# Full attention: exponentials over three banks in two slots, values of four heads issued together

## The edit

The 1024 banks of the full attention are counted through, and three successive banks make a triple, so that a triple crosses the bounds of steps. Six PSUM banks are two slots of a triple. ScalarE has one instruction for a triple (1536 columns, or 1024 where VectorE has the third bank), 342 in all. The values of all four heads of a step are issued together, two steps after it. The ring has eight triples, 24 banks, the eighth in room that is freed by keeping only two blocks of the attention's output and of its turned form. The vector chains are 69 as before, now in the third bank of a triple. The causal attention keeps its code.

```diff
+LATE_FULL = 2
+TRIPLE = 3
+RING_TRIPLES = 8
...
+BANKS = HG * len(STEPS[1])
+TRIPLES = -(-BANKS // TRIPLE)
...
+def last_reader(k):
+    return (TRIPLE * (k - RING_TRIPLES) + TRIPLE - 1) // HG
+
+def triples_at(p):
+    return [k for k in range(TRIPLES) if TRIPLE * k // HG == p]
...
-            chosen.append(st)
+            chosen.append(-(-HG * st // TRIPLE))
...
+            def full_exps():
+                s = attn[1]
+                for k in range(TRIPLES):
...
+                    if last_reader(k) >= 0:
+                        act.wait_ge(s["v1"], last_reader(k) + 1)
...
+                    heads = 2 if k in SHARED[1] else len(banks_of(k))
+                    act.wait_ge(s["sc"], k + 1)
+                    act.activation(full_probs(k, slice(0, heads)), ps[:, TRIPLE * (k % 2):TRIPLE * (k % 2) + heads, :],
+                                   ACT.Exp, scale=SCALE).then_inc(s["ex"], 1)
...
-                        dve.wait_ge(s["sc"], 2 * st + 2)
-                        dve.tensor_scalar(a, ps[:, 2 * ((2 * st + 1) % SLOTS) + 1, :], SCALE * LOG2E, EXP_LOW,
+                        dve.wait_ge(s["sc"], st + 1 if n else 2 * st + 2)
+                        bank = TRIPLE * (st % 2) + 2 if n else 2 * ((2 * st + 1) % SLOTS) + 1
+                        dve.tensor_scalar(a, ps[:, bank, :], SCALE * LOG2E, EXP_LOW,
...
-                            if st - 2 + PASS_AT[k] == p:
+                            if (TRIPLE * st // HG if n else st) - 2 + PASS_AT[k] == p:
...
+                def triple_scores(k):
+                    if k >= 2:
+                        pe.wait_ge(s["ex"], k - 1)
+                        if k - 2 in SHARED[1]:
+                            pe.wait_ge(s["cl"], shared_no(1, k - 2) + 1)
...
+                    for bank in banks_of(k):
...
+                        rows = slice(HALF * (h % 2), HALF * (h % 2) + depth)
+                        ins = pe.matmul(ps[:, TRIPLE * (k % 2) + bank % TRIPLE, :], ka[rows, i, h // 2, P * t:P * (t + 1)],
+                                        qa[rows, q % Q_RING, h // 2, :], start=True, stop=True)
+                    ins.then_inc(s["sc"], 1)
...
                 for p in range(NS + LOGITS_AT[n] + 1):
-                    if p + LAG < NS:
+                    ahead = triples_at(p + LAG)
+                    if n:
+                        for k in ahead[:1]:
+                            triple_scores(k)
+                    elif p + LAG < NS:
                         scores(p + LAG, 0)
-                    if p < NS:
+                    if n == 0 and p < NS:
                         values(p, 0)
                     for st in late_at(n, p):
+                        if n:
+                            values(st, 0)
                         values(st, 1)
-                    if p + LAG < NS:
+                    if n:
+                        for k in ahead[1:]:
+                            triple_scores(k)
+                    elif p + LAG < NS:
                         scores(p + LAG, 1)
```

More of the change, by code:

```diff
@@ L93, with banks_of, triple_of @@
 FIRST = [[min(st for st, step in enumerate(steps) if step[0] == q) for q in range(len(SEGS))] for steps in STEPS]
+BANKS = HG * len(STEPS[1])
+TRIPLES = -(-BANKS // TRIPLE)
+def banks_of(k):
+    return range(TRIPLE * k, min(TRIPLE * (k + 1), BANKS))
+def triple_of(st):
+    return (HG * st + HG - 1) // TRIPLE
+def last_reader(k):
+    return (TRIPLE * (k - RING_TRIPLES) + TRIPLE - 1) // HG
+def triples_at(p):
+    return [k for k in range(TRIPLES) if TRIPLE * k // HG == p]
 def vector_steps(n):
@@ L120, in late @@
     since = st - FIRST[0][len(SEGS) - GROUPS]
-    return min(LATE[n] if n else max(0, min(LATE[1], since // 2)), (left + 1) // 2)
+    return min(LATE_FULL if n else max(0, min(LATE[1], since // 2)), (left + 1) // 2)
 def late_at(n, p):
@@ L166, in hybrid_kernel @@
         zx = sb("zx", [P, TILES, ROW])
-        zT = sb("zT", [P, N_TOK])
-        att = zT[:, :].rearrange("p (t d) -> p t d", d=D)
+        turned = sb("turned", [P, N_TOK + 3 * BLK])
+        zT = turned[:, 0:N_TOK]
         ident = sb("ident", [P, P])
@@ L183, in hybrid_kernel, with turned_at @@
         tmp = sb("tmp", [P, TILES])
-        out_room = sb("out_room", [P, 3 * BLK])
-        o_sb = out_room[:, 0:2 * BLK].rearrange("p (r n) -> p r n", n=BLK)
-        attT = out_room[:, 2 * BLK:3 * BLK]
+        out_room = turned[:, N_TOK:N_TOK + 3 * BLK]
+        o_sb = out_room[:, BLK:3 * BLK].rearrange("p (r n) -> p r n", n=BLK)
+        spare = turned[:, 2 * BLK:5 * BLK].rearrange("p (r n) -> p r n", n=BLK)
+        def turned_at(b):
+            return slice(BLK * (b % 2), BLK * (b % 2 + 1))
         temps = sb("temps", [P, TEMPS, BLK])
@@ L194, in hybrid_kernel, with full_probs @@
                  ring[:, RING0 * 2 * BLK:].rearrange("p (r j n) -> p r j n", j=2, n=BLK)]
+        def full_probs(k, banks):
+            if k % RING_TRIPLES < RING_TRIPLES - 1:
+                at = TRIPLE * (k % RING_TRIPLES) * BLK
+                return ring[:, at:at + TRIPLE * BLK].rearrange("p (r n) -> p r n", n=BLK)[:, banks, :]
+            return spare[:, banks, :]
         ring1 = ring[:, RING0 * 2 * BLK:].bitcast(BF16)
@@ L505, in attention_loads @@
                     for q in range(Q_RING, len(SEGS)):
-                        sp.wait_ge(attn[1]["sc"], 2 * LAST[1][q - Q_RING] + 2)
+                        sp.wait_ge(attn[1]["sc"], triple_of(LAST[1][q - Q_RING]) + 1)
                         load_queries(1, q)
@@ L609, in load_upper @@
                         pool.wait_ge(s_stored[k], 16 * EXPERTS)
-                pool.wait_ge(attn[n]["sc"], 2 * LAST[n][GROUPS * (NBLK - 1) + i] + 2)
+                last = LAST[n][GROUPS * (NBLK - 1) + i]
+                pool.wait_ge(attn[n]["sc"], triple_of(last) + 1 if n else 2 * last + 2)
                 for e in (2 * i, 2 * i + 1):
@@ L690, in add_bias @@
                     pool.wait_ge(s_z[2], b + 1)
-                    pool.wait_ge(attn[1]["ex"], 20 + 24 * b)
+                    pool.wait_ge(attn[1]["ex"], 13 + 16 * b)
                     pool.tensor_tensor(x[:, ts, :], x[:, ts, :],
@@ L749, in last_copy_for_second, with causal_exps @@
                 act.copy(z_second[:, :, Z0:ROW], zx[:, TPB * b:TPB * (b + 1), Z0:ROW]).then_inc(s_copied, 1)
[L751 to L755, removed]
+            def causal_exps():
+                s = attn[0]
+                for st, (q, t, w) in enumerate(STEPS[0]):
+                    if st in SECOND_AT[0]:
+                        second_exp(0, SECOND_AT[0].index(st))
                     for pr in range(2):
@@ L762, in attention_exps @@
                             act.wait_ge(s[("v0", "v1")[pr]], st - depth + 1)
[L763 to L767, removed]
+                        heads = 1 if pr == 1 and st in SHARED[0] else 2
                         act.wait_ge(s["sc"], idx + 1)
@@ L770, in attention_exps @@
                                        ps[:, 2 * slot:2 * slot + heads, 0:w], ACT.Exp, scale=SCALE).then_inc(s["ex"], 1)
+            def full_exps():
+                s = attn[1]
+                for k in range(TRIPLES):
+                    for st in SECOND_AT[1]:
+                        if TRIPLE * k // HG >= st > TRIPLE * (k - 1) // HG:
+                            second_exp(1, SECOND_AT[1].index(st))
+                    if last_reader(k) >= 0:
+                        act.wait_ge(s["v1"], last_reader(k) + 1)
+                    for g in range(NBLK):
+                        if k == (3, 4, 6, 7)[g]:
+                            for side in range(2):
+                                act.wait_ge(rows_w[side][g], 2 * 3 * 16)
+                    heads = 2 if k in SHARED[1] else len(banks_of(k))
+                    act.wait_ge(s["sc"], k + 1)
+                    act.activation(full_probs(k, slice(0, heads)), ps[:, TRIPLE * (k % 2):TRIPLE * (k % 2) + heads, :],
+                                   ACT.Exp, scale=SCALE).then_inc(s["ex"], 1)
             def ffn_act(n):
@@ L795, in _ @@
             act.copy(bias[:, :], ps[:, 5, 0:D]).then_inc(s_bbc, 1)
-            attention_exps(0)
+            causal_exps()
             ffn_act(0)
             qkv_copies()
-            attention_exps(1)
+            full_exps()
             ffn_act(1)
@@ L935, in attention_vector @@
                 s, NS = attn[n], len(STEPS[n])
-                dst = (x if n == 0 else att)[:, :, :].rearrange("p t (g j d) -> p t g j d", g=GROUPS, j=HG)
+                dst = (x[:, :, :] if n == 0 else zT[:, 0:2 * BLK].rearrange("p (t d) -> p t d", d=D)).rearrange(
+                    "p t (g j d) -> p t g j d", g=GROUPS, j=HG)
                 def evict(q):
@@ L959, in normalise @@
                     else:
-                        dve.tensor_tensor(dst[:, ts, i, :, :], o[:, :, :, 0:HD], r, ALU.mult).then_inc(s["on"], 1)
+                        at = slice(TPB * (b % 2), TPB * (b % 2 + 1))
+                        dve.tensor_tensor(dst[:, at, i, :, :], o[:, :, :, 0:HD], r, ALU.mult).then_inc(s["on"], 1)
```

(96 more changed lines are left out.)

## What the kernel has to compute

```python
x = x + _L0_attn_a_ref(_layernorm(x))          # causal
x = x + _L0_ffn_ref(_layernorm(x), ...)
x = x + _L0_attn_b_ref(_layernorm(x), ...)     # full
x = x + _L0_ffn_ref(_layernorm(x), ...)

# inside the full attention
attn = jnp.einsum('bhnd,bhmd->bhnm', q * scale, k)
attn = jax.nn.softmax(attn, axis=-1)
out = jnp.einsum('bhnm,bhmd->bhnd', attn, v)
```

## Where the time went without the edit

| | before |
|---|---|
| median of 3 runs | 1078.04 us (1076.0 to 1079.06) |
| the profiled execution, its span | 1080.84 us, 1078.6 us |
| PE, ACT, DVE busy | 933.5 us (87%), 818.2 us (76%), 692.5 us (64%) |
| chain that ended last | PE 63%, DVE 12%, ACT 12% |

### One profiled run, no edit

The page is one execution under the profiler, slowest core; times in us unless marked ns, Lnnn a source line. Parts: engine busy times, 40 slices in busy tenths (PEclk is TensorE's granted clock), DMA queues, the critical chain, the costliest instruction groups (busy, mean ns, idle before and its releaser), DMA issues.

```text
span 1078.6 us, 20234 instructions
## 1 busy us (share of the span) xinstructions
PE 933.5 (87%) x7039; PEld 383.5 (36%) x7039; DVE 692.5 (64%) x1845; ACT 818.2 (76%) x1028; POOL 262.7 (24%) x366
## 2 busy tenths in 40 slices
PE   2999999999719998669999999999999999629992
PEld 1222222222219997322222222222222222229992
DVE  7263523565535665478998778877887788336654
ACT  2899999999604454179999999999999999315541
POOL 1432451133234555000100012000300040035552
PEclk9999999999959999789999999999999999859996
DMA  7979721643201111379000000000000031101114
GB/s 197 228 218 284 220 74 50 221 131 89 75 29 45 50 55 47 103 238 166 9 9 8 10 11 26 9 2 1 22 1 2 1 99 40 39 31 49 55 50 136
DMA packets 77210, 84.33 MB, mean 78 GB/s; under 512 B 7583, under 2 KB 65288, under 8 KB 77064
## 3 DMA queue, kind: packets, MB, share of 16 engines
q1 hardware_dynamic: 65240, 59.03, 19.7%
q0 software_dynamic: 10848, 23.23, 7.2%
q10 hardware_dynamic: 1040, 0.98, 0.3%
HBM read 38.72 MB, written 44.30 MB: 77 GB/s over the span
## 4 chain that ended last, share of the span: by engine, by line
PE 63%; DVE 12%; ACT 12%; issue 5%; DMA 5%; POOL 2%; SPq 0%; ACTq 0%; DVEq 0%; POOLq 0%
PE ps L1408 25%; PE ps L1376 18%; ACT ring L769 11%; PE ps L1520 5%; PE ps L1511 3%; PE ps L1512 3%; PE ps L1513 3%; DMA choice_rows<-ring,row_out 2%; POOL slot_rows L634 1%; PE ps L1416 1%; PE ps L1501 1%; DMA ring<-slot_rows,row_in 1%; PE ps L1290 1%; DVE temps L996 1%; PE ps L1437 1%
## 5 line engine op out<-in xcount | busy, mean ns | idle before, releaser
L769 ACT ACTIVATE ring<-ps 128x1024 f32<-128x1024 f32 (+3 forms) x832 | 696.8, 1047 | 24.0 <-PE ps L1376 23.4
L1408 PE MATMUL ps<-ring,vs 128*32 128x512 f32 (+3 forms) x3328 | 438.4, 583 | 0.0
L1376 PE MATMUL ps<-qa,ka 51*128 51x512 bf16 (+4 forms) x1664 | 284.6, 376 | 26.9 <-ACT ring L769 8.5
L1376 PEld LDWEIGHTS ps<-qa,ka 51*128 51x128 bf16 (+1 forms) x1664 | 72.6, 93 | 424.1 <-ACT ring L769 396.0
L782 ACT ACTIVATE ring<-ps 128x256 f32<-128x256 f32 (+1 forms) x114 | 52.0, 456 | 121.3 <-PE ps L1513 117.5
L1408 PEld LDWEIGHTS ps<-ring,vs 128*32 128x32 f32 x3328 | 69.7, 108 | 118.1 <-issue 102.3
L996 DVE TENSOR_SCALAR temps<-ps 128x512 f32<-128x512 f32 x78 | 53.5, 686 | 71.8 <-PE ps L1376 71.7
L550 POOL TENSOR_SCALAR_AFFINE_SELECT ring<-ring 128x256 f32<-128x256 f32 x128 | 51.7, 410 | 177.2 <-ACT ring L769 175.6
L1511 PE MATMUL ps<-zgT,w_lower 128*128 128x256 f32 x304 | 90.7, 298 | 2.1 <-DVE zgT L1182 2.1
L673 POOL DMA_INDIRECT choice_rows<-ring,row_out x76 | 74.3, 978 | 73.8 <-DVE ring L1216 61.9
L1512 PE MATMUL ps<-zgT,upper 128*128 128x256 f32 x304 | 87.2, 287 | 0.0
(11 more groups left out here) (173 smaller groups left out, 853.7 us busy)
## 6 DMA issues: line engine op xcount, KB each, us to landing
slot_rows<-pad_rows SPq DMA_DIRECT2D x6, 2730.0 KB, 20.8
upper<-upper_weights POOLq DMA_DIRECT2D x16, 512.0 KB, 4.9
qa<-score_rows SPq DMA_DIRECT2D x62, 96.0 KB
ka<-score_rows SPq DMA_DIRECT2D x16, 288.0 KB, 5.7
upper_weights<-temps SPq DMA_DIRECT2D x16, 256.0 KB, 2.0
ring<-choice_rows SPq DMA_DIRECT2D x16, 256.0 KB, 4.9
score_rows<-zT SPq DMA_DIRECT2D x7, 384.0 KB, 3.3
score_rows<-ring SPq DMA_DIRECT2D x6, 384.0 KB, 3.0
```

The costliest lines, as they stand in the source:

```text
L769: act.activation(probs[pr][:, st % depth, 0:heads, 0:w], ps[:, 2 * slot:2 * slot + heads, 0:w], ACT.Exp, scale=SCALE).then_inc(s["ex"], 1)
L1376: ins = pe.matmul(ps[:, 2 * slot + jj, 0:w], ka[rows, i, pr, P * t:P * (t + 1)], qa[rows, q % Q_RING, pr, BLK - w:BLK], start=True, stop=True)
L1408: ins = pe.matmul(ps[32 * h:32 * (h + 1), 6 + q % 2, BLK - w:BLK], vs[:, t, c0:c0 + 32], probs[pr][:, st % (RING0, RING1)[pr], j, 0:w], st ...
```

## Expected

The prediction took ScalarE to bound the full attention: 31 us saved there, some 20 us taken back by TensorE and couplings, so the end comes 11 us earlier, at 1067 us, with 1050 to 1086 in 8 of 10 cases.

## Timing with the edit

Slower: a run takes 2.3% more time than it did.

The changed kernel takes 1104.33 us against 1077.13 us in the same comparison, a ratio of 1.0234 with a 95% interval of 1.0213 to 1.0255: it is slower by about 25 us. (One of its four runs took 1790 us; the median counts it, the ratio leaves it out, and the others lie between 1100.93 and 1106.4 us.)

What follows compares the result with a forecast made beforehand.

Steps and rivals of the forecast that it cites:

- What the wider instruction saves: ScalarE in the full attention: 170 fewer exponentials at about 0.18 us fixed cost each remove 31 us.
- The lone third score: TensorE in the full attention: a triple alone between values spends 0.30 us on its third score, 26 us more in all.
- What TensorE takes back: Full attention: TensorE, at 418 us plus turning, projection and routing, and the couplings take back some 20 of 31 us.
- The two slots: Full attention: late scores or bank reads reach ScalarE sooner; successive triples without values between wait for one another's slot.
- the rival: Full attention: ScalarE stands 0.5 us behind a late-slot triple every three steps, 43 us against 31, about 1090 us; slower: chance 0.21.
- VectorE: Full attention: a vector chain lasts 4.89 us; with five in sixteen steps VectorE is nearly full at the new pace.

## Looking back

### Why the prediction was wrong

**The main cause.** Making triples in two slots is what cost the time. With the triples alone turned back into pairs in three slots, and the ring and the joint issue of the values kept, the kernel took 1081.04 us against 1080.26 us before; with them it takes 1104 us. Three scores hold TensorE as long as four (0.531 and 0.535 us up to the values behind them), so TensorE's own work in the full attention grew from 415.5 to 436.8 us, beyond the 424.9 us of ScalarE. And two slots keep it waiting at the second of two triples that follow each other, 29.8 us in all. By these sums the growth alone would not explain a loss, as 436.8 us are still less than the 449.4 us that the full attention lasted before. But TensorE's waits stayed, 36.4 us against 33.9; where it had waited for a busy ScalarE it now waits for a slot to come back.

**What the wider instruction saves: the step that failed first.** The prediction took 0.18 us as the cost of every exponential whatever its width, and 31 us for 170 of them. Measured from start to start, back-to-back exponentials are 0.477, 0.904 and 1.331 us apart for one, two and three banks, so the cost is 0.050 us, and 170 of them are 8.5 us. The price had been found by sharing out ScalarE's busy time, 411.57 us for 412 wide and 64 narrow ones. At 0.904 and 0.477 us these are 403 us. The other 8.6 us were waits that the busy time hides, because an instruction's record runs on after the next one could have started; and as the narrow ones were the remainder of the sum, all of it fell on 64 instructions. A second error took part of this away again: the prediction's 0.915 us for a wide exponential, from a step of 1.83 us, were not ScalarE's pace alone (two wide ones take 1.808 us). With 0.904 us the same sum would have come to 0.32 us. And its own prices, 0.915 and 0.54 us, leave 0.165 us, not 0.18, which is 28 us for 170 instructions.

**The lone third score: forecast, and nearly right in size.** The prediction gave 26 us more of TensorE's time for third scores that have no partner. The rest of TensorE's time, its waits left out, grew by 21 us. Taking most of the third score away in a quarter of the triples made the kernel 11 us faster at 1093.26 us.

**What TensorE takes back: the step that decided.** The prediction had TensorE's 418 us, to which turning, projection and routing were to be added, and did not add them; it kept ScalarE as the bound and counted TensorE and the couplings as something that takes back 20 of ScalarE's 31 us. With all its work TensorE needs 437 us where ScalarE needs 425 us, and its waits come on top: the pace changes hands. Then what ScalarE saves is worth little. With 34 us of exponentials taken from the changed kernel, more than the 31 us that the prediction hoped for, it took 1096.64 us, only 8 us less, against 1080.26 us before. So the saving was sized wrongly, but even this much less work for ScalarE did not bring the kernel back.

**The two slots: seen, and put into the rival.** The prediction said that two triples that follow each other without values between them must wait for one another's slot, but it priced this only in the case in which the kernel ends slower, at 0.5 us in three steps. Measured are 0.41 us at each of 73 such places. It took this for a delay that ScalarE suffers, set it against a saving of 31 us and came to 1090 us; the saving was 8.5 us, TensorE's own 21 us stood beside it, and the end was at 1104 us. The wait comes from the time that a slot takes to come back, 2.2 us from its first score over the exponential to its next score, and mostly not from a backlog of ScalarE, which stood idle before the exponential at 52 of the 73 places; with 34 us of other exponentials taken away these waits were still 27.1 us. How much of the 25 us would go with these waits alone was not measured by a run, since six banks hold no third triple. With TensorE's own work brought back to 420 us the full attention was still 8 us longer than before though ScalarE had 8.5 us less to do, and 35 us of waits stood between the triples in a row; that this is their price is read from the trace.

**VectorE: forecast as nearly full, and no limit.** The prediction counted a vector chain in five of sixteen steps; 69 in 256 are 4.3. VectorE's busy time in 510 to 900 us fell from 326 to 308 us, as the slower kernel does fewer steps in that window, and its chains waited for scores.

### What to carry to other kernels

An instruction's fixed cost is read from the distance between the starts of back-to-back ones, not from its recorded length or from shares of a busy time, in which records overlap and short waits vanish. Before a fewer-and-wider change is credited to the busiest engine, the time of the next one is added up with all its work for the new shape: here the full attention lasted 449 us, 433 of them ScalarE's own work, and TensorE's own work went from 416 to 437. Then the time that a slot takes to come back is set against the work that lies between its two uses; here it was 2.2 us against some 1.8 us, and the difference became a wait of TensorE even where ScalarE stood idle. In this kernel, where scores go through the array in pairs, groups of an even number cost less than triples, and three slots of two banks did better than two slots of three; the slots were not tried apart from the odd groups.

### What the runs showed of the hardware

Scores on the two halves of the array's rows start 3 ns apart and run side by side; the third score of a triple starts 0.226 us after the first. TensorE goes on to the values 0.319 us after the start of two scores, 0.531 us after that of three and 0.535 us after that of four. That two of them run at once agrees with the Trainium skill, "TensorEngine Tiling (Array Packing)", section "Key Properties", by which tiles of the array work independently.

In the kernel before, a ScalarE exponential of 1024 columns that nothing follows closely is recorded with 1.02 us, and back-to-back ones start 0.904 us apart and are recorded with 1.15 us in the median.
